# A perceiver block on one core: where two contexts are split, where query stores are awaited, and where dot products stand

## The diff under test

The buffers of the split queries and their store semaphores move to the scope that both of the first blocks share, so that the first block ends without waiting for the query stores; the second block waits for them before it loads queries. In the first block only contexts 0 and 1 are split (two were moved to the second block, between the splits of the first keys on ScalarE and ahead of the first spread of queries on GpSimd); contexts 4 and 5 are loaded in the second block. The store of the last token's values is issued before the last query store. In the token stage `row_terms` moves from behind the second normalisation to just in front of `projections`, the splits of y.

```diff
@@ perceiver_block @@
+            q_out = [[sb_in(early, f"q_{part}{u}", [P, KC, 4 * P], F16) for u in range(2)]
+                     for part in ("hi", "lo")]
+            q_stored = [sem_in(early, f"q_stored{u}") for u in range(2)]
...
@@ cross_queries, sync @@
+            for b in range(2):
+                load_context(nc, sp, ctx_main, contexts, b, b)
             store(NG - 2, 0)
-            for b in range(6):
-                load_context(nc, sp, ctx_main, contexts, b, b % 4)
-            store(NG - 1, 1)
-            for u in range(2):
-                sp.wait_ge(q_stored[u], 16 * NG)
             sp.wait_ge(vl_done, 1)
             sp.dma_start(v_last_rows, vl[:, :]).then_inc(v_stored, 16)
+            for b in range(2, 4):
+                load_context(nc, sp, ctx_main, contexts, b, b)
+            store(NG - 1, 1)
             sp.wait_ge(v_stored, 16)
@@ cross_queries, gpsimd @@
-            for b in range(4):
+            for b in range(2):
                 low_context(nc, pool, contexts, b, b)
@@ cross_queries, scalar, last_tokens @@
-                for b in range(4):
-                    act.wait_ge(ctx_landed[b % 2], 16 * (b // 2 + 1))
+                for b in range(2):
+                    act.wait_ge(ctx_landed[b], 16)
                     nc.scalar.copy(c_hi[b // 2][:, :, b % 2, :], c_raw[b % 2][:, :, :]).then_inc(c_hi_done, 1)
@@ cross_attention, sync @@
+            for u in range(2):
+                sp.wait_ge(q_stored[u], 2 * 16 * 4)
             load_queries(0, 0)
             load_last(0, 0)
+            for b in range(4, 6):
+                load_context(nc, sp, ctx_main, contexts, b, b % 4)
@@ cross_attention, gpsimd @@
-            spread(0, 0, 0, 0)
+            for b in range(2, 4):
+                low_context(nc, pool, contexts, b, b)
+            spread(0, 0, 0, 4)
@@ cross_attention, scalar @@
-            for m in range(KC):
+            for m in range(2):
+                high_keys(0, 0, m)
+            for b in range(2, 4):
+                high_context(b, b, b // 2 + 1)
+            for m in range(2, KC):
                 high_keys(0, 0, m)
@@ token_stages, vector, one @@
                     normalise(n, u, 2)
                     if isinstance(n, int) and n == 0:
                         dve.wait_ge(s["mask_done"], BPT)
-                    row_terms(n)
                 F(2, 3, 4)
                 if front:
                     low_T(s["x2T_hi_done"], x2T_hi, x2T_lo, s["x2T_lo_done"], n)
...
                 if front and not (isinstance(n, int) and n == NG - 1):
                     bias_in(n + 1)
                 if front:
+                    row_terms(n)
                     projections(n)
```

More of the change, by code:

```diff
@@ L107, in perceiver_block @@
             c_lo_done = sem_in(early, "c_lo_done")
+            q_out = [[sb_in(early, f"q_{part}{u}", [P, KC, 4 * P], F16) for u in range(2)]
+                     for part in ("hi", "lo")]
+            q_stored = [sem_in(early, f"q_stored{u}") for u in range(2)]
             contexts = (c_raw, c_hi, c_lo, ctx_landed, c_hi_done, c_lo_done)
             cross_queries(nc, sem_in, sb_in, psum, x, xWq, xWk, xWv, ctx_main, ctx_last, ident, ones,
-                          q_rows, xWk_hi, xWk_lo, xWv_hi, xWv_lo, k_last_hi, k_last_lo, v_last_rows,
-                          contexts)
+                          q_rows, q_out, q_stored, xWk_hi, xWk_lo, xWv_hi, xWv_lo, k_last_hi, k_last_lo,
+                          v_last_rows, contexts)
             cross_attention(nc, sem_in, sb_in, psum, ctx_main, v_last_rows, xWk_hi, xWk_lo, xWv_hi,
-                            xWv_lo, k_last_hi, k_last_lo, ident, ones, q_rows, o_rows, late_w, late_hi,
-                            late_lo, contexts, float(DH) ** -0.5, w1_t, w2_t, sign1, sign2, sum1, mag2,
+                            xWv_lo, k_last_hi, k_last_lo, ident, ones, q_rows, q_stored, o_rows, late_w,
+                            late_hi, late_lo, contexts, float(DH) ** -0.5, w1_t, w2_t, sign1, sign2, sum1, mag2,
                             bq, bk, y_bias, u_row, c_scaled, float(D) ** -0.5)
@@ L137, in cross_queries @@
 def cross_queries(nc, sem_in, sb_in, psum, x, xWq, xWk, xWv, ctx_main, ctx_last, ident, ones, q_rows,
-                  wk_hi, wk_lo, wv_hi, wv_lo, k_last_hi, k_last_lo, v_last_rows, contexts):
+                  q_out, q_stored, wk_hi, wk_lo, wv_hi, wv_lo, k_last_hi, k_last_lo, v_last_rows, contexts):
     KC, TOKENS = wk_hi.shape[1], x.shape[0]
@@ L161, in cross_queries @@
         xT_lo = [sb_in(ctx, f"xT_lo{u}", [P, KC, GROUP], F16) for u in range(2)]
-        q_hi = [sb_in(ctx, f"q_hi{u}", [P, KC, GROUP], F16) for u in range(2)]
-        q_lo = [sb_in(ctx, f"q_lo{u}", [P, KC, GROUP], F16) for u in range(2)]
+        q_hi, q_lo = q_out
         stats = sb_in(ctx, "stats", [P, TILES, 6])
@@ L184, in cross_queries @@
         q_lo_done = sem_in(ctx, "q_lo_done")
-        q_stored = [sem_in(ctx, f"q_stored{u}") for u in range(2)]
         raw_landed = [sem_in(ctx, f"raw_landed{r}") for r in range(2)]
@@ L447, in cross_attention @@
 def cross_attention(nc, sem_in, sb_in, psum, ctx_main, v_last_rows, wk_hi, wk_lo, wv_hi, wv_lo,
-                    k_last_hi, k_last_lo, ident, ones, q_rows, o_rows, late_w, late_hi, late_lo, contexts,
+                    k_last_hi, k_last_lo, ident, ones, q_rows, q_stored, o_rows, late_w, late_hi, late_lo, contexts,
                     SCALE, w1_t, w2_t, sign1, sign2, sum1, mag2, bq, bk, y_bias, u_row, c_scaled,
```

## The program it belongs to

```python
x = x + xattn(layernorm(x), ctx, ctx)    # 16 heads of 32; ctx has 257 tokens per batch
x = x + attn(layernorm(x))               # one head of 512, causal over the 32 tokens; biases bq, bk, bv
x = x + ffn(layernorm(x))                # 512 -> 2048 -> 512, weights alpha * sign(w), exact gelu

def attn(x):
    q, k, v = x @ Wq + bq, x @ Wk + bk, x @ Wv + bv
    scores = where(causal, q @ k.T / sqrt(512), -1e30)
    e = exp(scores - max(scores)); w = e / sum(e)     # max and sum over all pairs of a batch
    return w @ v
```

## Where the time went without the edit

| | |
|---|---|
| median of 3 runs | 2806.71 us (2805.76 to 2807.07) |
| profiled execution: its own time, its span | 2807.9 us, 2806.2 us |
| TensorE (PE) busy | 2695.7 us, 96% |
| VectorE (DVE) busy | 1613.4 us, 57% |
| ScalarE (ACT) busy | 1241.7 us, 44% |
| GpSimd (POOL) busy | 673.3 us, 24% |
| PE idle before the `gelu_hi` matmuls of the second feed-forward layer (L1526), released by `gelu_lo` | 34.9 us |
| PE idle before its first matmul of the cross stage (L943), released by its own queue | 14.0 us |
| mean granted clock of PE, as a share of full speed | 0.988 |

### Its profile

The page is one execution under the profiler, slowest core; times in us unless marked ns, Lnnn a source line. Parts: engine busy times, 40 slices in busy tenths (PEclk is TensorE's granted clock), DMA queues, the critical chain, the costliest instruction groups (busy, mean ns, idle before and its releaser), DMA issues. The chain is left out here.

```text
span 2806.2 us, 49556 instructions
## 1 busy us (share of the span) xinstructions
PE 2695.7 (96%) x17846; PEld 1620.4 (58%) x17846; DVE 1613.4 (57%) x3662; ACT 1241.7 (44%) x2905; POOL 673.3 (24%) x1474
## 2 busy tenths in 40 slices
PE   7899989999999999999999999998699999999999
PEld 4455555555555555555555555554366666666656
DVE  7445544555555555555555555554566666666664
ACT  4244434444444444444444444443144444444444
POOL 2133333333333333333333333331000000000000
PEclk9999999999999999999999999999799999999999
DMA  5412231222222222222112211210200101001000
GB/s 184 156 51 83 74 78 42 57 57 72 60 56 56 71 61 57 57 71 60 56 50 57 53 50 53 59 45 8 57 23 27 43 23 45 23 23 45 23 31 16
DMA packets 161164, 155.33 MB, mean 55 GB/s; under 512 B 82544, under 2 KB 127600, under 8 KB 160496
## 3 DMA queue, kind: packets, MB, share of 16 engines
q1 hardware_dynamic: 161008, 153.40, 19.0%
HBM read 125.84 MB, written 25.43 MB: 54 GB/s over the span
## 5 line engine op out<-in xcount | busy, mean ns | idle before, releaser
L833 DVE SCALAR_TENSOR_TENSOR kT_lo<-psum,kT_hi 128x512 f16<-128x512 f32 x256 | 177.1, 692 | 454.6 <-ACT kT_hi L739 454.6
L943 PE MATMUL psum<-c_hi,xWk_hi 128*128 128x512 f16 x1024 | 389.1, 380 | 14.0 <-PEq L151 14.0
L743 ACT ACTIVATE v_hi<-psum 128x512 f16<-128x512 f32 x256 | 152.9, 597 | 546.5 <-PE psum L943 546.5
L943 PE MATMUL psum<-c_lo,xWk_hi 128*128 128x512 f16 x1024 | 389.1, 380 | 0.0
L943 PE MATMUL psum<-c_hi,xWk_lo 128*128 128x512 f16 x1024 | 388.9, 380 | 0.0
L943 PE MATMUL psum<-xWv_hi,c_hi 128*128 128x512 f16 x1024 | 388.3, 379 | 0.0
L943 PE MATMUL psum<-xWv_lo,c_hi 128*128 128x512 f16 x1024 | 388.1, 379 | 0.0
L943 PE MATMUL psum<-xWv_hi,c_lo 128*128 128x512 f16 x1024 | 388.1, 379 | 0.0
L133 POOL TENSOR_TENSOR c_lo<-ctx_raw,c_hi 128x1024 f16<-128x1024 f32 x128 | 276.3, 2159 | 446.0 <-ACT c_hi L735 427.6
L839 DVE SCALAR_TENSOR_TENSOR v_lo<-psum,v_hi 128x512 f16<-128x512 f32 x256 | 177.0, 692 | 341.7 <-ACT v_hi L743 341.7
L749 ACT ACTIVATE e<-psum,neg_max 128x257 f32<-128x257 f32 x512 | 236.2, 474 | 276.3 <-DVE neg_max L828 276.3
(11 more groups left out here) (217 smaller groups left out, 5506.0 us busy)
## 6 DMA issues: line engine op xcount, KB each, us to landing
ctx_raw<-in_ctx_main SPq DMA_DIRECT2D x128, 512.0 KB, 3.7
xs<-in_x SPq DMA_DIRECT2D x8, 1024.0 KB, 6.6
v_rep<-v_last_rows SPq DMA_DIRECT2D x128, 64.0 KB, 3.4
ffn_raw<-in_w_t SPq DMA_DIRECT2D x16, 512.0 KB, 4.4
xb<-in_x SPq DMA_DIRECT2D x16, 512.0 KB, 4.9
out<-res_out SPq DMA_DIRECT2D x32, 256.0 KB, 3.5
q_hi_rows<-q_hi SPq DMA_DIRECT2D x8, 512.0 KB, 3.1
q_lo_rows<-q_lo SPq DMA_DIRECT2D x8, 512.0 KB, 4.5
```

The lines of the kernel that those rows point to most:

```text
L743: nc.scalar.mul(v_hi[u][:, t, :], v_bank(t), W_UNSCALE).then_inc(v_hi_done, 1)
L833: nc.vector.scalar_tensor_tensor(out=kT_lo[r][:, m, :, 0:S], in0=k_bank(m), scalar=W_UNSCALE, in1=kT_hi[r][:, m, :, 0:S], op0=ALU.mult, op ...
L943: mm = nc.tensor.matmul(bank, a, b, start=(n == 0), stop=(n == len(steps) - 1))
```

## Timing with the edit

The changed kernel takes 2769.36 us, the median of four runs (2768.43 to 2770.96), against 2806.89 us for the kernel before, timed beside it: 37.5 us less. The profiled executions have spans of 2766.7 and 2806.2 us, 39.5 us apart. The part up to the first result of the token stage (first write of `res` on VectorE at 1975.9 us before, 1963.9 us after) gave 12.0 us of that, the token stage 27.5 us. The spans differ by more than the medians because the profiled execution of the kernel before took 1.0 us more than its median (2807.9 us) and that of the changed kernel 0.9 us less (2768.43 us).

A forecast was written before the change was run, and what follows sets the result against it. TensorE, busy 96% of the span, was taken as the engine everything else must keep up with, so its idle time counts. Terms: 27.6 + 1 + 11.3 + 2 - 1 = 41 us less, so 2766 us, range 2761 to 2776.

The forecast's parts named there:

- The dots: Token stage: gelu splits and the matmul behind them start 1.84 us earlier in fifteen rounds, 27.6 us less.
- Nothing lost at the new place: Ahead of the splits of y: the dots fill 1.84 us of VectorE's idle time and should cost nothing.
- The stall that the prediction feared on its other side: Token rounds: dots delay both splits of y, scores stall 1.84 us a round, old stall stays; 2823 us, slower 0.02.
- Round 0: Token stage, first round, with no gelu: moving the dots may give 1 us.
- TensorE's idle time at the stage boundary: End of the query stage: the new stage starts at about 126.5 us instead of 137.85, 11.3 us sooner.
- What held the last queries back: Stage boundary: ScalarE splits the last queries only at 127.37, behind four contexts, while TensorE stands for 13.99 us.
- The clock: Start of the new stage: the half-speed start, seven matmuls 0.42 us apart, should mostly go, 2 us less.
- 1 us taken off for a narrow fit at the first scores: First scores 15.6 us into the stage, contexts and query spread on GpSimd done about 14 us in; 1 us deducted.

## Afterwards

### Why the prediction was right, and which terms were mis-sized

The measured gain, 37.5 us, comes from two separate stalls of TensorE that the change took away: 27.6 us from the dot products' place on VectorE (with them alone moved, the kernel took 2779.3 us against 2806.86), and 11.6 us from the end of the query stage (that part alone: 2795.29 us). The prediction named both and said 41 us less, 2766 us; the kernel takes 2769.36.

- **The dots: 15 rounds of 1.84 us, 27.6 us.** The step was that the splits of the gelu outputs start sooner by what the dots took, and TensorE with them. Right. VectorE works its instructions off in program order; in the round from 2274 us two dots and a mask row stood between the normalisation and three queued gelu splits, and TensorE waited 1.85 us for the first of them. With the dots moved, TensorE's idle time behind these splits fell from 34.9 to 7.1 us in all, and the mean round, from the first write of `res` in round 1 to that in round 15, shrank from 50.59 us ((2726.8 - 2018.6) / 14) to 48.74 ((2689.1 - 2006.7) / 14), by 1.84 us. The Trainium skill, "TensorE: Matmul & The Clock Gate", Architectural detail, has VectorE's queue as a strict FIFO; the trace agrees, as the splits follow the dots without any idle time of VectorE at 2281.11 us.
- **Nothing lost at the new place,** just ahead of the splits of y, on which the scores wait. Right. VectorE idled 1.84 us before the first split of y, and the dots and the mask row take 1.92 us up to it (2263.96 to 2265.88). The scores wait for the second split, which still starts after 1.39 us of idle time. The stall that the prediction feared on its other side did not come: TensorE waits 2.1 us, once, for a low half of y, before and after alike.
- **Round 0, which has no feed-forward work yet: 1 us.** Wrong, it gave nothing: from its first write of `res` to that of round 1 it takes 42.76 us before and 42.81 after. No gelu split queues behind the dots there. In their new place they only use up idle time ahead of the first split of y, which fell from 4.22 to 2.55 us.
- **TensorE's idle time at the stage boundary: 11.3 us less.** 10.6 measured (13.99 to 3.43). The chain was the one forecast: TensorE's last query matmul, 0.60 us of split, 0.69 us of low half, two stores' issue; the restart came at 126.96 us instead of 126.5.
- **What held the last queries back: the splits of four contexts ahead of them on ScalarE.** Right as a place in the order, but the splits alone were not the price. With all four split in the first block but the first two loads issued ahead of the last store but one, the gap stayed at 3.44 us. With those loads behind that store, as before, it was 9.01 us: from 116.11 us, when the first context has landed, ScalarE waits 6.5 us more for data and computes 4.2 us on the splits before it comes to the last queries. With the late loads and only two contexts split, it was 3.43 us. So either the earlier loads or two splits fewer was enough, and the change made both. The other 5.0 us of the old 13.99 (13.99 - 9.01) were, by the trace before, the query stores awaited in the first block (the second issued at 131.17) and the store of the last values behind them (issued at 135.41, stage start 137.85). Awaiting the query stores alone, put back in the changed kernel, cost 3.0 us of idle time; that the store of the last values makes up the rest was not tested alone. The loads of contexts 4 and 5, which also stood ahead of the last query stores, did not hold them back: the loads were issued by 129.10 us, and the last low half of the queries, which the stores need too, was ready only at 130.55.
- **The clock: 2 us back, because the half-speed start of the stage should mostly go.** This is the term that was furthest off: 0.7 us. The prediction counted seven matmuls 0.42 us apart in the kernel before; the trace has eleven such intervals, from 137.85 to 142.49, so there was 2.4 us to win (5.14 - 2.78 below). From the first key matmul to the first key split it took 5.14 us before (137.85 to 142.99) and 4.47 after (126.96 to 131.43); 2.78 us is the time at full speed (127.62 to 130.40, in the run with four contexts first). The shorter gap did not spare the half-speed spell: the granted clock was still full when TensorE restarted, fell 0.65 us later and stayed at 1.2 GHz for 3.4 us of busy time. How much comes back differs between executions: with the boundary part of the change alone, and the same gap of 3.43 us, the stretch took 4.38 us, and with only the dots moved, and the old gap, 4.93 us.
- **1 us taken off for a narrow fit at the first scores,** forecast 15.6 us into the stage, with GpSimd done about 14 us in. Not needed: TensorE is busy without a break from 126.96 to 150 us. On GpSimd the splits of contexts 2 and 3 end at 139.9 us, the spread of the queries at 142.3 and the copies of the last keys, which the scores wait for too, at 142.75, 15.8 us in; the scores start at 144.18, 17.2 us in. Both came 1.6 to 1.8 us later than forecast, and the room between them, 1.4 us, is about what was forecast.

By the spans of the two profiled executions: 27.5 (token stage) + 10.6 (gap) + 0.7 (clock) + 0.3 (TensorE ends its last queries at 123.53 instead of 123.86) + 0.5 (the wait for the transposed weights, 8.0 to 7.5 us, which the change does not touch: it is 7.4 us with the dots alone moved) = 39.6 us, of 39.5.

### What to carry to other kernels

On an engine that works in program order, look behind every long instruction whose result is not needed soon: if a short one that another engine waits for stands behind it, the long one belongs to the next stretch in which that engine idles anyway, and the rows show how long that stretch is (1.84 us here, for 1.84 us of work). At a stage boundary, ask of each wait who still needs it: a store that only the next stage's loads depend on can be awaited there, and prefetches that an engine will soon wait for should stand in the queue ahead of a store that waits for late results. Before splitting work is moved away because it stands in front of something, read whether it computes or waits for a load: here, once the first context had landed, it was 4.2 us of work against 6.5 us of waiting, and with two loads issued earlier all four splits could stay where they were.

### What the runs showed of the hardware that was not expected

The same idle time of TensorE, 3.43 to 3.44 us, was followed by a half-speed spell in the changed kernel (from 127.6 to 131.0 us) and in the one with two contexts and late loads, where it began 0.65 and about 1.1 us after TensorE restarted; by one from the restart itself, until 130.2 us, in the kernel with the boundary alone changed; and by none in the run with four contexts first. TensorE's first matmuls with the boundary alone changed:

```profile
126.90 0.59 PE L954 MATMUL psum<-c_hi,xWk_hi 128*128 128x512 f16 x1 [3.43 <-PEq L154]
127.28 0.63 PE L954 MATMUL psum<-c_lo,xWk_hi 128*128 128x512 f16 x1
```

The granted clock by stretches, of the run with four contexts first and then of the changed kernel (busy time of PE, PEld, DVE, ACT, POOL; PEclk; DMA share; GB/s):

```profile
126.00:128.00 2.00, 0.38 (x2) 0.22 (x3) 0.27 (x1) 0.00 (x0) 0.42 (x1) 1.00 0.58 206
128.00:130.00 2.00, 2.00 (x11) 0.89 (x10) 0.00 (x0) 0.00 (x0) 1.03 (x3) 1.00 0.93 326
```

```profile
126.00:128.00 2.00, 1.04 (x5) 0.44 (x6) 0.00 (x0) 0.00 (x0) 1.08 (x3) 0.91 0.94 332
128.00:129.00 1.00, 1.00 (x4) 0.45 (x3) 0.00 (x0) 0.00 (x0) 0.37 (x1) 0.50 1.07 379
129.00:130.00 1.00, 1.00 (x4) 0.30 (x2) 0.00 (x0) 0.00 (x0) 0.00 (x0) 0.50 0.09 23
```

So after a gap of this length the way to the first key split took 4.47, 4.18 and 4.38 us in the three kernels with a spell, 1.4 to 1.7 us more than the 2.78 us without one, and what decides it was not tested. The Trainium skill, "TensorE: Matmul & The Clock Gate", Part 1, calls the watch on TensorE's activity that sets its clock "free-running": it does not reset when a kernel starts. The different outcomes after equal gaps agree with that, but no run here varied the moment of the gap alone.
